# Layer 0's experts write to pair places, two semaphore banks take turns, and expert blocks end without a GpSimd drain

## The diff under test

The semaphores come from two fixed banks of 48 numbers that the stages use in turn, and GpSimd clears and raises the next stage's bank (`arm`) while the present stage runs; a third set (`ZERO`) that starts at zero holds the semaphores of gathers, scatters and reloads. All start values become 4. The expert blocks end without GpSimd's drain. In layer 0 the first pick of row n has place n and the second place 3125 + n in a DRAM tensor `pair`; the scatter writes there without adding, X stays in SBUF and isn't stored, and the two halves of `pair` are loaded into XN and Y, where layer 1's front adds them to X group by group. Layer 1's experts go on adding into the output.

```diff
+START = 4
+ZERO = range(120, 152)
+BANKS = (range(152, 200), range(200, 248))
+FRONT_SEMS, ADJ_SEMS, MIX_SEMS, UP_SEMS, TAIL_SEMS, ROUTE_SEMS, EXPERTS_SEMS, TAIL1_SEMS, GCN_SEMS, PROJECT_SEMS, GAT_SEMS = 25, 35, 48, 12, 12, 26, 30, 10, 10, 15, 16
+class Banks:
+    def __init__(self, nc):
...
+        for bank in BANKS:
+            nc.gpsimd.sem_clear(bank)
+        self.arm(nc.gpsimd, 2)
+        nc.all_engine_barrier()
+
+    def arm(self, eng, count):
+        self.armed = count
+        eng.sem_clear(BANKS[self.stage % 2])
+        for sem in self.sems[self.stage % 2][:count]:
+            eng.sem_inc(sem, START)
 class Memory:
-    def block(self):
-        for sem, start in zip(self.sems, self.starts):
-            if start:
-                self.nc.gpsimd.sem_inc(sem, start)
-        self.nc.all_engine_barrier()
-        return self.stack.enter_context(self.nc.Block())
-
-    def clear(self):
-        self.nc.clear_and_free_semaphores(self.sems)
+    def block(self, **how):
+        return self.stack.enter_context(self.nc.Block(**how))
 def front(...):
...
             def rows(g):
                 if x_landed is not None:
-                    sp.wait_ge(x_landed[g], 32)
+                    sp.wait_ge(x_landed[g], 64)
...
             def statistics(g, b):
                 dve.wait_ge(x_in[b], (g - b) * 16 + 32 + START)
+                if x_landed is not None:
+                    tiles = bass.ds(g * GROUP, GROUP)
+                    for part in (K.XN, K.Y):
+                        nc.vector.tensor_tensor(K.X[:, tiles, :], K.X[:, tiles, :], part[:, tiles, :], ALU.add)
+                        dve.drain()
...
         @block.gpsimd
         def _(pool):
+            K.banks.arm(pool, next_sems)
 def route(...):
...
-            sp.dma_start(sums[NODES:NODES + ROWS], K.X[:, 0, :]).then_inc(kept, 16)
-            sp.dma_start(sums[NODES + ROWS:NODES + 128], K.X[0:128 - ROWS, 0, :]).then_inc(kept, 16)
-            view = sums[0:NODES].rearrange("(t p) c -> p t c", p=ROWS)
+            if not L0:
+                sp.dma_start(sums[NODES:NODES + ROWS], K.X[:, 0, :]).then_inc(kept, 16)
+                sp.dma_start(sums[NODES + ROWS:NODES + 128], K.X[0:128 - ROWS, 0, :]).then_inc(kept, 16)
             for g in range(GROUPS):
-                tiles = slice(g * GROUP, (g + 1) * GROUP)
-                rows_dma(sp, view[:, tiles, :], K.X[:, tiles, :], kept)
+                if not L0:
+                    tiles = slice(g * GROUP, (g + 1) * GROUP)
+                    rows_dma(sp, sums[0:NODES].rearrange("(t p) c -> p t c", p=ROWS)[:, tiles, :], K.X[:, tiles, :], kept)
...
-            nc.gpsimd.iota(node[:], [[ROWS, TILES], [0, 2]], base=1, channel_multiplier=1,
+            nc.gpsimd.iota(node[:], [[ROWS, TILES], [NODES if L0 else 0, 2]], base=1, channel_multiplier=1,
                            allow_small_or_imprecise_dtypes=True).then_inc(made, 1)
+            K.banks.arm(pool, EXPERTS_SEMS)
 def experts(...):
...
-        block = m.block()
+        block = m.block(no_gpsimd_drain=True)
...
-                view = sums[0:NODES].rearrange("(t p) c -> p t c", p=ROWS)
+                view = sums[0:2 * NODES].rearrange("(n t p) c -> n p t c", n=2, p=ROWS)
                 for g in range(GROUPS):
                     tiles = slice(g * GROUP, (g + 1) * GROUP)
-                    rows_dma(sp, K.X[:, tiles, :], view[:, tiles, :], landed_x[g])
+                    rows_dma(sp, K.XN[:, tiles, :], view[0, :, tiles, :], landed_x[g])
+                    rows_dma(sp, K.Y[:, tiles, :], view[1, :, tiles, :], landed_x[g])
...
                     out=sums[:], out_offset=bass.IndirectOffsetOnAxis(ap=K.slot_dst[:, t:t + 1], axis=0),
-                    in_=out[t % 4][:], in_offset=None, compute_op=ALU.add).then_inc(scattered[t % 4], 16)
+                    in_=out[t % 4][:], in_offset=None,
+                    compute_op=ALU.bypass if L0 else ALU.add).then_inc(scattered[t % 4], 16)
             for t in range(8):
                 gather(t)
+            K.banks.arm(pool, next_sems)
             for t in range(X.slot_tiles):
                 if t:
                     pool.wait_ge(scattered[(t - 1) % 4], ((t - 1) // 4 + 1) * 16)
```

More of the change, by code:

```diff
@@ L58, in rows_dma, with __init__ @@
     eng.dma_start(out[DMA_ROWS:ROWS], in_[DMA_ROWS:ROWS]).then_inc(sem, 16)
+class Banks:
+    def __init__(self, nc):
+        self.stage, self.armed = 0, 0
+        self.zero = [nc.alloc_semaphore(f"from_zero{n}", num=n) for n in ZERO]
+        nc.gpsimd.sem_clear(ZERO)
+        self.sems = [[nc.alloc_semaphore(f"signal{n}", num=n) for n in bank] for bank in BANKS]
+        for bank in BANKS:
[7 more added lines that the diff above has]
+            eng.sem_inc(sem, START)
 class Memory:
-    def __init__(self, nc, stack, stage):
+    def __init__(self, nc, stack, stage, banks):
         self.nc, self.stack, self.stage = nc, stack, stage
-        self.sems, self.starts = [], []
-        stack.callback(self.clear)
-        self.tick = self.sem("tick")
+        self.unused, self.signals = list(banks.sems[banks.stage % 2][:banks.armed]), {}
+        banks.stage += 1
     def sb(self, name, shape, dt=F32):
@@ L74, in ps, with sem, carry @@
         return self.stack.enter_context(self.nc.psum_tensor(f"{self.stage}_{name}", list(shape), dt))
[L76 to L79, removed]
-    def block(self):
-        for sem, start in zip(self.sems, self.starts):
-            if start:
-                self.nc.gpsimd.sem_inc(sem, start)
-        self.nc.all_engine_barrier()
-        return self.stack.enter_context(self.nc.Block())
-    def clear(self):
-        self.nc.clear_and_free_semaphores(self.sems)
-def carry(eng, m):
-    eng.nop().then_inc(m.tick, 1)
+    def sem(self, name):
+        assert name not in self.signals
+        self.signals[name] = self.unused.pop(0)
+        return self.signals[name]
+    def block(self, **how):
+        return self.stack.enter_context(self.nc.Block(**how))
+def carry(eng, tick):
+    eng.nop().then_inc(tick, 1)
 def layer_norm_stats(dve, nc, src, stats, mv, var_eps, n):
@@ L222, in _, with front @@
                            allow_small_or_imprecise_dtypes=True)
-def front(nc, K, stage, w_y, y_width, w_kv, w_q, y_scale, x_from=None, x_landed=None):
+def front(nc, K, stage, w_y, y_width, w_kv, w_q, y_scale, x_from=None, x_landed=None, next_sems=0):
     with ExitStack() as st:
-        m = Memory(nc, st, stage)
+        m = Memory(nc, st, stage, K.banks)
         wy = m.sb("wy", (128, KC, y_width))
@@ L804, in _ @@
                     direction(s + 3)
+                if s == 4:
+                    K.banks.arm(pool, UP_SEMS)
         @block.tensor
@@ L953, in build_adjacency @@
             m.sem(n) for n in ("down_done", "parts_ready", "half_summed"))
-        parts_free = m.sem("parts_free", start=2)
+        parts_free = m.sem("parts_free")
         turned, turn_used = m.sem("turned"), m.sem("turn_used")
@@ L1297, in gin_up, with _ @@
         ps = [m.ps(f"ps{i}") for i in range(7)]
-        arrived = [m.sem(f"in{i}", start=START + 32) for i in range(4)]
+        arrived = [m.sem(f"in{i}") for i in range(4)]
         used, summed, moved, turned, w_in = (m.sem(n) for n in ("used", "summed", "moved", "turned", "w_in"))
         block = m.block()
+        @block.gpsimd
+        def _(pool):
+            K.banks.arm(pool, TAIL_SEMS)
         @block.sync
@@ L1372, in gin_up_tail, with _ @@
         var_ready, std_ready = ([m.sem(n + str(i)) for i in range(2)] for n in ("var_ready", "std_ready"))
+        tick = m.sem("tick")
         block = m.block()
+        @block.gpsimd
+        def _(pool):
+            K.banks.arm(pool, ROUTE_SEMS)
         @block.vector
@@ L1489, in route @@
     with ExitStack() as st:
-        m = Memory(nc, st, f"route{X.layer}")
+        m = Memory(nc, st, f"route{X.layer}", K.banks)
         wr = m.sb("wr", (128, KC, E))
@@ L1563, in _ @@
                 sp.wait_ge(saved, g * 32 + 32 + START)
-                carry(sp, m)
+                carry(sp, tick)
             sp.wait_ge(w_in, loads * 16 + START)
             sp.wait_ge(weights_in, X.ring * X.parts * 16 + START)
-            sp.wait_ge(kept, 32 + GROUPS * 32 + START)
+            if not L0:
+                sp.wait_ge(kept, 32 + GROUPS * 32 + START)
         @block.gpsimd
@@ L1728, in _ @@
             dve.wait_ge(rows_found, 1 + START)
-            at, empty, from_ = (place_f[:, i, :] for i in range(3))
+            at, empty, to, from_ = (place_f[:, i, :] for i in range(4))
             found = ps_r[:, 0:2 * X.slot_tiles].rearrange("p (n s) -> p n s", n=2)
@@ L1732, in _ @@
             v.tensor_scalar(empty, found[:, 0, :], 0.0, spare[:], ALU.is_equal, ALU.mult)
+            if L0:
+                v.tensor_scalar(from_, found[:, 0, :], float(NODES + 1), -float(NODES), ALU.is_ge, ALU.mult)
             v.tensor_copy(K.slot_gate[:, 0:X.slot_tiles], found[:, 1, :])
             dve.drain()
-            v.tensor_tensor(from_, at, empty, ALU.add)
```

(50 more changed lines are left out.)

105 lines of the change are left out of this document (53 added, 52 removed).

## The computation

```python
xn = ln(x)
x  = x + L0_gnn(xn, edges) + L0_mix(xn)          # GIN convolutions down and up; linear attention + MLP
r  = ln(ln(x)) * gamma + beta                    # the rows that layer 0's experts read
x  = x + sum(share[e] * (gelu(r @ W1[e] + b1[e]) @ W2[e] + b2[e]) for e in top2(r @ Wr + br))      # 8 experts
xn = ln(x)
x  = x + L1_gnn(xn, edges) + L1_mix(xn)          # GCN, then GAT; linear attention
r  = ln(x)
x  = x + sum(share[e] * ((silu(r @ w1[e]) * (r @ w2[e])) @ w3[e]) for e in top2(r @ gate_w + gate_b))  # 16 experts
```

## The kernel as it stood

| | before |
|---|---|
| time, median of 3 runs (lowest to highest) | 2519.98 us (2512.33 to 2521.67) |
| profiled execution: time, span | 2512.58 us, 2510.8 us |
| TensorE matmul busy | 2002.9 us (80%) |
| VectorE / ScalarE / GpSimd busy | 1507.1 / 1023.5 / 493.6 us |
| granted TensorE clock, mean | 0.894 of full speed |
| bytes moved by DMA | 190.16 MB |
| adding scatter, one: time on GpSimd; issue to landing | 1.59 us; 3.9 us (median) |
| gather, one: time on GpSimd; issue to landing | 0.99 us; 2.8 us (median) |
| first reload of X from `sums`, issued at | 1246.17 us |
| VectorE sum of a group (125 x 1280 f32), one | 1.49 us |

### One profiled run, no edit

The page is one execution under the profiler, slowest core; times in us unless marked ns, Lnnn a source line. Parts: engine busy times, 40 slices in busy tenths (PEclk is TensorE's granted clock), DMA queues, the critical chain, the costliest instruction groups (busy, mean ns, idle before and its releaser), DMA issues. The chain is left out here.

```text
span 2510.8 us, 41634 instructions
## 1 busy us (share of the span) xinstructions
PE 2002.9 (80%) x12047; PEld 1619.5 (65%) x12047; DVE 1507.1 (60%) x3958; ACT 1023.5 (41%) x1839; POOL 493.6 (20%) x478
## 2 busy tenths in 40 slices
PE   7848888688884247888579679859999965899997
PEld 4536666556542136777445567638888864899997
DVE  3479999788618774333145622259999847344443
ACT  4525555455300123555345144236666631333332
POOL 0000000166400003555300000000000000454443
PEclk9979999887895558999889889889999976999999
DMA  2023333400270351333310054302212044544232
GB/s 65 0 68 125 124 124 119 143 1 1 75 200 0 104 156 38 55 54 54 65 37 0 7 152 137 83 2 63 62 50 62 25 159 147 150 110 84 46 48 32
DMA packets 96003, 190.16 MB, mean 76 GB/s; under 512 B 13719, under 2 KB 65576, under 8 KB 95922
## 3 DMA queue, kind: packets, MB, share of 16 engines
q1 hardware_dynamic: 72882, 157.76, 21.5%
q0 software_dynamic: 23040, 31.47, 7.9%
HBM read 121.34 MB, written 67.85 MB: 75 GB/s over the span
## 5 line engine op out<-in xcount | busy, mean ns | idle before, releaser
L1906 PEld LDWEIGHTS experts_ps_h<-experts_xt,experts_up 128*128 128x128 f32 x2944 | 346.5, 193 | 62.6 <-issue 58.4
L1906 PE MATMUL experts_ps_h<-experts_xt,experts_up 128*128 128x128 f32 x2944 | 356.0, 278 | 38.4 <-ACT experts_xt L1940 38.4
L2499 PE MATMUL gat_ps_o<-Y,gat_prob_t 125*125 125x256 f32 x1250 | 274.0, 379 | 0.0
L1997 DVE COPY experts_up<-up 128x1024 f32 (+1 forms) x184 | 128.5, 727 | 240.6 <-ACT experts_hid L1950 167.2
L2499 PEld LDWEIGHTS gat_ps_o<-Y,gat_prob_t 125*125 125x125 f32 x1250 | 232.7, 188 | 33.8
L1175 PE MATMUL adj_ps_w<-adj_one_k,adj_one_s 128*125 128x500 bf16 x1000 | 178.2, 304 | 82.0 <-DVE adj_one_k L1106 58.7
L1918 PE MATMUL experts_ps_o<-experts_down,experts_hid 128*128 128x256 f32 x960 | 226.8, 379 | 0.3 <-ACT experts_hid L1950 0.3
L1965 ACT ACTIVATE experts_down<-down 128x1024 f32 (+1 forms) x120 | 138.8, 1156 | 173.4 <-DVE experts_out L2017 110.5
L1918 PEld LDWEIGHTS experts_ps_o<-experts_down,experts_hid 128*128 128x128 f32 x960 | 173.1, 190 | 19.2 <-issue 0.5
L1175 PEld LDWEIGHTS adj_ps_w<-adj_one_k,adj_one_s 128*125 128x125 bf16 x1000 | 98.2, 138 | 132.1 <-DVE adj_one_k L1106 58.7
L1867 POOL DMA_INDIRECT experts_rows<-expert_rows,slot_src x120 | 124.4, 1037 | 256.8 <-POOLq L86 220.8
(11 more groups left out here) (359 smaller groups left out, 3796.1 us busy)
## 6 DMA issues: line engine op xcount, KB each, us to landing
adjacency<-adj_tile SPq DMA_DIRECT2D x25, 683.6 KB
adjacency_t<-adj_tile_t SPq DMA_DIRECT2D x25, 683.6 KB
adj_in<-adjacency_t SPq DMA_DIRECT2D x25, 683.6 KB
gcn_adj<-adjacency SPq DMA_DIRECT2D x25, 683.6 KB
cnt<-adjacency_t SPq DMA_DIRECT2D x25, 683.6 KB
up<-in_L_ffn_w SPq DMA_DIRECT2D x32, 512.0 KB, 6.1
down<-in_L_ffn_w SPq DMA_DIRECT2D x16, 512.0 KB, 7.4
expert_rows<-route_row SPq DMA_DIRECT2D x10, 560.0 KB
```

The costliest lines, as they stand in the source:

```text
L1906: last = nc.tensor.matmul(ps[:, h * 128:(h + 1) * 128], w[:, k * H + h * 128:k * H + (h + 1) * 128], xt[b][:, k, :], start=(k == 0), stop= ...
L1997: last = nc.vector.tensor_copy(ups[r % 2][n][:], X.ups[n][:, bass.ds(place, 1), :].rearrange("p e w -> p (e w)"))
L2499: last = nc.tensor.matmul(ps_o[b][0:ROWS, 0:C], prob_t[:, s * ROWS:(s + 1) * ROWS], K.Y[:, s, :], start=(s == 0), stop=(s == TILES - 1))
```

## Expected

Stage changes, where every engine stands still, and the hand-over to layer 1's front were taken to matter; TensorE, busiest, does the same work. 2520 - 22 + 4 + 5 = 2507 us, taken as 2506, range 2493 to 2521.

## Timing with the edit

The edit hardly moved the run time (-0.44%).

| | before | after |
|---|---|---|
| time, median of 20 runs each (lowest to highest) | 2516.90 us (2511.84 to 2521.67) | 2506.01 us (2497.09 to 2512.63) |
| ratio of after to before | | 0.9956, 95% interval 0.9946 to 0.9966 |
| profiled execution, span | 2510.8 us | 2505.5 us |

A forecast was written before the change was run, and what follows sets the result against it.

The forecast's parts named there:

- The stage changes: At stage changes, all engines idle: some 330 semaphore starts at about 0.066 us leave the barrier, 20 us, plus 2 us undrained end.
- The hand-over: Layer 0's experts to layer 1's front: reloads start about 12 us earlier, doubled bytes cost 15 us, transposes about 4 us later.
- the first group's sums: Layer 1's front: the two sums of each group add 3 us of VectorE, hidden in the first group.
- dropping the store of X: In the route: dropping this store saves nothing, as VectorE sets the route's pace.
- the sums: Layer 1's front: two sums per group add 3 us of VectorE; in four groups half or less stalls TensorE, some 5 us.
- one more off: Whole kernel: 2506 us taken instead of the summed 2507, as some first-wait time shrinks with it.
- The step by which it would have been slower: Scatters and stage changes: plain writes land no sooner, semaphore work costs half; -11 + 16 + 13 = +18, 2538 us; slower 0.10.

## Review

### Why the forecast time held, and which of its steps did not

**The main cause.** The change is two changes of opposite sign. Semaphores armed in the stage ahead, with expert blocks that end undrained, take idle time out of every stage change: alone they made the kernel 0.8% faster (2492.6 us against 2514.9, ratio 0.9918). The pair places alone made it 0.7% slower (2530.9 us against 2514.9, ratio 1.0072). Together they leave 0.44%, 2506.0 us against 2516.9. What the pair places lose, they lose in layer 1's front: their two sums on VectorE cost 16 us there, more than the 6 us that their plain scatters win in the expert loop; and the 11 us by which the reload starts sooner are eaten by its doubled length. The forecast was 2506 us, but it rests on errors that cancel.

**The stage changes: right in kind, a little small.** The prediction took about 0.066 us for each of 330 semaphore starts and 2 us for the undrained end, 22 us. In the traces the thirteen stage changes from the one into the adjacency on are 25.6 us shorter, the start is 1.2 us later, as the banks are cleared there first, and the end is 4.4 us shorter. After the change nine of the thirteen take 0.26 to 0.32 us whatever the number of semaphores, where they took 1.4 to 3.2 us; the other four went from between 2.7 and 7.9 us to between 0.6 and 4.0 us. The drain alone is worth 3.8 us at the end: with it put back, 8.0 us pass from the last scatter to the end, against 4.2. Not all of the gain arrives: banks and undrained blocks alone gave 22.3 us by the medians, 20.6 by the ratio, 24.7 by the spans. About 2 us is lost at the hand-over, where the stage change is shorter by 2.2 us but the first transposes come no sooner after the first reload (20.0 us with banks alone, 20.1 before). What else is missing was not resolved.

**The hand-over: right.** The prediction had the reload starting 12 us sooner after the last row, then 15 us lost to its doubled bytes, and the transposes about 4 us later. From the last row gated to the first reload the time fell from 15.9 to 4.7 us, from there to the first transposes it grew from 20.1 to 35.3 us, and the sum from 35.9 to 40.0 us: 4.1 us. A plain scatter lands in 2.4 us (3.9 with adding) and holds GpSimd for 0.99 us (1.59). The prediction took a tile for 4.45 us; in the kernel before a tile took 4.56 us on average and the chain of scatters 4.76 us a step, and by the last tile the scatter was 12.1 us late. With plain writes a tile took 4.44 us and the last scatter was 2.2 us late. The front's weights are issued last, from 1243.99 us on, and TensorE then stands for 10.8 us, until 1256.05 us, at its wait for them and the first normalised rows, which were ready at 1254.07 us. By the Trainium skill ("DMA: Bandwidth & Descriptors", section "Queues, rings and completion order") each DMA engine takes the descriptors of one ring in order. The trace agrees: the transfers run at 189 to 272 GB/s until 1254 us and at 103 GB/s in the last 2 us before the transposes, and the weights were issued last. Two smaller steps held as well: the first group's sums are hidden (35.1 us from the first reload to the transposes without the sums, 35.3 with them), and dropping the store of X saved nothing (the route took 124.6 us in the kernel before and with the pair places alone).

**Missed: the expert loop itself.** The prediction has no term for the loop. It became 6.1 us shorter (266.2 to 260.2 us), and with banks and undrained blocks alone, changing only the scatter's operation from adding to writing shortened it by 7.5 us. The loop runs round VectorE and ScalarE: copy of the weights, gating, copy of the down weights, activation. In the kernel before, VectorE's copy of a tile's up weights took 0.70 us where GpSimd was idle and 0.86 us on average, up to 1.05, where it overlapped an adding scatter on GpSimd (31 of them). In the timeline of one tile:

```profile
1047.31 1.67 POOL L1874 DMA_INDIRECT sums<-experts_out,slot_dst  x1 [1.81 <-DMA sums<-experts_out,slot_dst]
1047.94 0.96 DVE L1997 COPY experts_up<-up 128x1028 f32 x1 [2.99 <-ACT experts_hid L1950]
```

and in the kernel after, where the copy meets a gather and never a scatter:

```profile
1046.71 0.97 POOL L1909 DMA_INDIRECT experts_rows<-expert_rows,slot_src  x1 [0.30 <-issue]
1047.56 0.70 DVE L2041 COPY experts_up<-up 128x1028 f32 x1 [2.96 <-ACT experts_hid L1994]
```

VectorE's three instructions of a tile (copy, bias addition, gating) took 0.80 + 0.41 + 0.38 us on average in the kernel before and 0.70 + 0.42 + 0.36 us in the kernel after, 0.13 us less a tile. Over 56 tiles that is 7.1 us, against the 6.1 us that the loop lost; between the two kernels that differ only in the scatter's operation it is 7.3 us against 7.5. ScalarE's steps are the same to 0.01 us. So the gain is time that VectorE lost beside GpSimd's DMA instructions. How much it loses is set by the moment, and not by adding alone. In the kernel before, 18 copies that started 0.54 to 0.75 us after an adding scatter all ended 1.59 us after its start, and 6 that started 0.57 to 0.77 us after a gather all ended 1.50 us after its start (up to 0.94 us long). The other 19 copies beside a single GpSimd instruction started earlier or later than that and kept 0.70 us, but for one of 0.77. In the kernel after, 49 of the 50 copies beside a gather started 0.77 to 0.89 us after it, just late enough, and all 50 kept 0.70 us (at most 0.71). Adding scatters step at 4.76 us against tiles of 4.56, so they drift past VectorE's instructions, which is the likely reason that they meet them at the wrong moment; no run here shifts the moment alone.

By the Trainium skill ("SBUF — State Buffer", section "SBUF: two separate sides") VectorE and GpSimd share a pair of ports that one of them holds for a whole instruction, and a float32 copy within SBUF is one that needs it. The traces agree in part: no copy slowed down without an overlap, but those that did waited only for a part of GpSimd's instruction, at most 0.35 us, and ended before the scatter did.

**Wrong: the sums.** This is the step that failed: "in the other four half of it or less stalls TensorE, some 5 us". Without the two sums, all else equal, the stretch from the first transposes to the mix tail takes 119.6 us instead of 135.8, and the whole kernel takes 2488.4 us, 17.6 us less than with them (15.6 us less if each is taken against the kernel before that ran beside it). So the sums cost 16 us, more than the 11.9 us that VectorE spends on them in those four groups, and three times what was forecast. VectorE was busy for about half of the stretch (65 of 121 us), but the sums stand right before the key that TensorE waits for, and that key was already just late before the change (2.4 us of waits, seven times, at most 0.4). In the kernel after the same wait is 13.7 us, up to 3.2 us at a time, and three times the granted clock falls at such a wait:

```profile
1267.92 1.49 DVE L316 TENSOR_TENSOR X<-X,XN  x1
...
1268.06 0.71 PE L418 MATMUL front_acc<-front_val,front_key 125*128 125x129 f32 x4 [0.32 <-DVE front_key L343]
...
1269.56 1.49 DVE L316 TENSOR_TENSOR X<-X,Y  x1 [0.15 <-issue]
1271.12 1.73 DVE L118 BATCH_NORM_STATS2 front_stats<-X 125x6 f32 x5
...
1274.12 0.42 DVE L343 SCALAR_TENSOR_TENSOR front_key<-front_e_kv,front_r_kv 125x256 f32<-125x256 f32 x1
...
1274.59 1.00 PE L418 MATMUL front_acc<-front_val,front_key 125*128 125x129 f32 x4 [3.24 <-DVE front_key L343]
```

The group of four matmuls took 0.71 us before that wait and 1.00 us after it. The granted clock was 1.00 (2.4 GHz) from 1264.7 to 1274.9 us and 0.50 (1.2 GHz) for the 3.4 us behind that; behind or at three of these four long waits 13.6 us ran at the lower level, where the kernel without the sums had none after its first 9.5 us. Of the 16.2 us, 11.2 are longer waits for the key and 5.1 are the same matmuls taking longer (114.8 us against 109.75 without the sums). With one sum instead of two the stretch took 124.5 us and its clock was 0.96, as with none.

**The sum of it.** The prediction's terms were -22 for the stage changes, +4 for the hand-over and +5 for the sums, -13 in all, and it took one more off. The traces give -28.8 for the idle time, of which 2.2 are already in the hand-over's +4.1 and 1.6 in the front's stretch; then +4.1, -6.1 for the loop, and +14.7 for the front's stretch. That is -12.3, where the 20 runs show -10.9 and the two spans -5.3; the 7 us between the terms and the spans lie in stages whose own work is the same, "up" above all. The sums were too cheap by 11 us, the loop was not seen (6 us) and the idle time was taken 5 us too low: these cancelled almost wholly, which is luck. The last of it is luck too: the prediction started from 2520 us, the median of three runs, and twenty runs give 2516.9. So the change was forecast as 14 us and was 10.9, and the time of 2506 us came out because the start was 3 us too high as well.

**The step by which it would have been slower** (plain writes land no sooner than adding ones, and the semaphore work costs half) did not occur: 2.4 us against 3.9, and the idle time shrank by more than forecast. The 13 us in that step's sum have no working.

### What to carry to other kernels

Before work is moved onto an engine that is half idle, look at where in its program the new instructions stand and which wait of the busiest engine comes next: here 11.9 us of VectorE work cost 16 us, because it stood ahead of the one operand that was already just in time. A change that bundles an overhead saving with a data-path rewrite should be timed in its two halves; here the saving alone, 2492.6 us, beats the bundle's 2506.0 us. Where a queue still has a large reload in it, a shorter barrier behind it can gain nothing: the hand-over's stage change became 2.2 us shorter and the transposes came no sooner.

### What the runs showed of the hardware

- An adding indirect scatter of 128 rows of 1 KB held GpSimd for 1.59 us and landed in 3.9 us; a plain one 0.99 us and 2.4 us. A chain in which each waits for the one before ran at 4.76 us a step on average with adding ones, behind tiles of 4.56 us, and kept up with tiles of 4.44 us with plain ones.
- VectorE's copy of 128 x 1028 float32 in SBUF took 0.70 us, and up to 1.05 us where it overlapped an adding scatter on GpSimd. Copies that started 0.54 to 0.75 us after the scatter all ended 1.59 us after its start; those that started 0.57 to 0.77 us after a gather (0.99 us on GpSimd) all ended 1.50 us after its start, up to 0.94 us long, and those that started 0.78 us or more after a gather kept 0.70 us.
- GpSimd's drain at the end of a block with indirect DMAs took 3.8 us at the end of the program (8.0 against 4.2 us from the last scatter), and nothing where another engine ended the block later (22.8 against 23.3 us from the first reload to the next stage).
- Nine stage changes took 0.26 to 0.32 us once the semaphore work was off their path, where they had taken 1.4 to 3.2 us with it.
- TensorE's granted clock fell from 1.00 to 0.50 for 3.4 to 6.8 us at three of four waits of over 3 us, and at none of the waits of 1.7 us or less in the same work.
